# Another order of the steps on ScalarE and GpSimd in the preparation of an attention and expert kernel

## The chip, the cores and the metric

The kernel runs on one core of a Trainium2 chip. Each core has five engines with a queue each, worked off in order: TensorE (PE, matrix products and transposes, PEld its weight loads), VectorE (DVE), ScalarE (ACT), GpSimd (POOL) and SyncE (SP, here only DMA). They wait for each other by semaphores. The metric is the device time of one execution in microseconds (us); the kernel before takes 1030.34 us (median of three runs, 1029.09 to 1030.43).

## The reference

One layer of cross attention and one layer of experts, each with a residual connection:

```python
x = x + xattn(ctx, layernorm(x), mask)      # x 2048 x 256, ctx 1601 x 192
x = x + experts(layernorm(x))               # 8 experts, the best 2 of each row

# xattn: 4 heads of 64
xn = layernorm(ctx) * g + b;  ln = layernorm(latents) * g2 + b2
q  = ln @ Wq.T
kv = concat([xn @ Wkv.T, ln @ Wlkv.T])      # keys of the context, then of the latents
qn, kn = rmsnorm(q) * SCALE, rmsnorm(k)     # per head
out = softmax(where(mask, qn @ kn.T, -max)) @ v @ Wo.T + bo
```

The latents are the normalized rows of x, so the 29 key tiles of 128 rows are 13 tiles of context (1601 rows, padded) and 16 latent tiles.

## The kernel before

The change is in the preparation. It takes the 29 tiles one after another through a pipeline written by hand in each engine's queue; no scheduler stands behind it, and the order of calls in the code is the order on the engine. Constants: `NC` 13 context tiles, `NT` 16 latent tiles, `NK` 29 tiles. A step s works on several tiles at once (`s.back(k)` is tile s-k). Each engine has a function `pro` (two for TensorE and ScalarE's halves `a`, `b`, `c`, `q`):

- VectorE (line 946): `xn` normalizes tile s+1 (L943); `ss` sums the squares of tile s-2 per head (L953); the low part of the keys of tile s-4 goes into `S1` (L958, shown as S<-bK,S); then `rn` (L965, L968) from `nrm`, and with it `qn` (L974, latent tiles only) and `knat` of tile s-2 (L979), both read from `bA`. Statistics of the latent rows (L920, L925) are computed between the steps of context tiles 4 to 9.
- TensorE (line 1328): transposes `xn` of tile s into `bX` (L1333), projects tile s-1 into `bA` (queries and keys, L1345), transposes `qn` of tile s-17 (L1357), projects tile s-1 into `bV` (L1362), and transposes the keys `knat` of tile s-3 into `bK` (L1373). The projection into `bA` waits for `knat` of the tile two before, because the bank is used again. The key transposes wait for `S2` and `S1` of the tile before (semaphores `s2` and `klo`).
- ScalarE (line 672), in this order: part `b` squares `bA` of tile s-2 into `bSq` (L679); part `c` copies the keys of tile s-4 into `S2` (L685); part `b` takes the root `nrm` of tile s-2 (L690) and copies `V` (L696); part `a` writes `xT` of tile s with the scale and bias of `cols` (L705); part `q` writes `QT` of tile s-18 (L714).
- GpSimd (loop over t): clears a part of `S2` of a later tile (L475), adds the bias to the rows of x (`x_bias`), and copies the high parts of the keys of tile t-2 into `S1` (`keys_hi`, L492). In its iteration t = 28 it first clears `Q2` with two memsets (L517, L519).

When all tiles are through, TensorE waits for the memsets of `Q2` (`q20`), then forms pieces of 464 scores for the row maxima of the first unit (L1402) in six banks, and VectorE reduces each into `mpart` (L1042). After 32 of them the attention units start, 16 in all, and behind them routing and experts. The first loads on ScalarE's queue are four small ones of `cols` and two of the context weights `wc`, beside the large loads that SyncE issues.

Of the kernel before, what the change touches and what calls it, by code (L numbers as in the profile page):

```python
# [4 lines left out]
F32 = mybir.dt.float32  # L5
# [5 lines left out]
ACT = mybir.ActivationFunctionType  # L11
AX = mybir.AxisListType.X

P = 128
TOK, DIM = 2048, 256
CTX, CIN = 1601, 192
H, D = 4, 64
# [3 lines left out]
NK = NC + NT  # L21
# [108 lines left out]
def build(nc, x, ctx_in, mask, ln_x_g, ln_x_b, ln_l_g, ln_l_b, qn_g, kn_g, w_lat, w_ctx, wo_t, bo,  # L130
# [7 lines left out]
    def sb(name, shape, dt=F32, at=stack):  # L138
        return at.enter_context(nc.sbuf_tensor(name, shape, dt))

    def bank(name, n=1, at=stack):
        return at.enter_context(nc.psum_tensor(name, [P, n, 512], F32))

    with stack:
        names = {}

        def sem(name):

            if name not in names:
                names[name] = stack.enter_context(nc.semaphore(name))  # L150
            return names[name]
# [5 lines left out]
        cols = sb("cols", [P, 8], at=small)  # L157
# [104 lines left out]
        wc = sb("wc", [P, 2, 2 * DIM], at=t0)  # L262
        xT = sb("xT", [P, 2, 2, P], at=t0)
# [12 lines left out]
        ss = sb("ss", [P, 2 * H], at=t0)  # L276
        nrm = sb("nrm", [P, 2 * H], at=t0)
# [7 lines left out]
        Q1, Q2 = QQ[:, :, 0, :], QQ[:, :, 1, :]  # L285
# [17 lines left out]
        bX = [bank(f"bX{i}", at=ph) for i in range(2)]  # L303
# [155 lines left out]
        def _(pool):  # L459
# [13 lines left out]
            def rest_zero(lo, hi):  # L473

                pool.memset(S2[D:P, :, lo * P:hi * P].bitcast(F32), 0.0).then_inc(sem("s20"), 1)  # L475

            def k_mask(t):
                if t >= 2:
                    pool.wait_ge(sem("kT_mm"), t - 1)
                pool.wait_ge(sem("mcol"), 3)  # L480
                pool.tensor_copy(knat[:, t % 2, :, D + 1], mcol[:, t:t + 1].to_broadcast([P, H]))\
                    .then_inc(sem("kmask"), 1)

            def x_bias(t):
                if t >= 2:
                    pool.wait_ge(sem(f"xb_st{t % 2}"), 16 * (t // 2))
                pool.tensor_tensor(xbs[:, t % 2, :], V[:, NC + t, :], bob[:], ALU.add).then_inc(sem("xb"), 1)

            def keys_hi(t):

                pool.wait_ge(sem("s2"), t + 1)
                pool.tensor_copy(S1[0:D, :, t * P:(t + 1) * P], S2[0:D, :, t * P:(t + 1) * P].bitcast(F32))\  # L492
                    .then_inc(sem("s1"), 1)
# [8 lines left out]
            for t in range(NK + 2):  # L502
                if t < NC + 2:
                    k_mask(t)
                    pool.wait_ge(sem("kmask"), t + 1)
                if t + 4 < NK:
                    rest_zero(t + 4, t + 5)
                    pool.wait_ge(sem("s20"), t + 2)
                if t == 3:
                    pool.wait_ge(sem("c_bo"), 16)  # L510
                    pool.wait_ge(sem("x_in"), 16)
                if 3 <= t < 3 + NT:
                    x_bias(t - 3)
                    pool.wait_ge(sem("xb"), t - 2)
                if t == NK - 1:
                    pool.wait_ge(sem("v_mm"), NK)
                    pool.memset(Q2[D:P, :, :].bitcast(F32), 0.0).then_inc(sem("q20"), 1)  # L517
                    pool.wait_ge(sem("q20"), 1)
                    pool.memset(Q2[D:D + 2, :, :].bitcast(F32), 1.0).then_inc(sem("q20"), 1)  # L519
                    pool.wait_ge(sem("q20"), 2)  # L520
                if t >= 2:
                    keys_hi(t - 2)
                    pool.wait_ge(sem("s1"), t - 1)

            NZ = len(POOL_SUMS)

# [130 lines left out]

        @block.scalar
        def _(act):
            for n, g in enumerate((ln_x_g, ln_x_b)):  # L660
                for k in range(2):
                    r = min(P, CIN - k * P)
                    act.dma_start(cols[0:r, 2 * n + k:2 * n + k + 1],
                                  g[k * P:k * P + r].rearrange("(p a) -> p a", a=1)).then_inc(sem("cols"), 16)
            act.dma_start(wc[0:P, 0, :], w_ctx[0:P, :]).then_inc(sem("wc_in"), 16)
            act.dma_start(wc[0:CIN - P, 1, :], w_ctx[P:CIN, :]).then_inc(sem("wc_in2"), 16)

            def deviations(lo, hi, src, n, name):
                act.wait_ge(sem("bn"), n)
                act.activation(sda[:, lo:hi], src, ACT.Sqrt, bias=eps[:, 0:1]).then_inc(sem(name), 1)  # L670

            def pro(s, a, b, c, q=0):
                if b:
                    t = s.back(2)
                    lo = 0 if b == 'l' else DIM
                    act.wait_ge(sem("qk_mm"), t.v + 1)
                    if not (t.i is None and t.off < 1):
                        act.wait_ge(sem("ss"), t.v)
                    act.activation(bSq[:, 0, lo:2 * DIM], bA[t.par][:, 0, lo:2 * DIM], ACT.Square)\  # L679
                        .then_inc(sem("sq"), 1)  # L680
                if c:
                    c_ = s.back(4)
                    act.wait_ge(sem("kT_mm"), c_.v + 1)
                    act.wait_ge(sem("s20"), 1 if s.i is None and c_.v < 4 else c_.back(2).v)
                    act.copy(S2[0:A, :, bass.ds(c_.v * P, P)],  # L685
                             bK[0:A, 0, :].rearrange("p (h c) -> p h c", h=H)).then_inc(sem("s2"), 1)
                if b:
                    lo = 0 if b == 'l' else H
                    act.wait_ge(sem("ss"), t.v + 1)
                    act.activation(nrm[:, lo:2 * H], ss[:, lo:2 * H], ACT.Sqrt, scale=1.0 / D)\  # L690
                        .then_inc(sem("nrm"), 1)
                if b:
                    act.wait_ge(sem("v_mm"), t.v + 1)
                    if b == 'l':
                        act.wait_ge(sem("xb"), t.back(NC).v + 1)
                    act.copy(V[:, bass.ds(t.v, 1), :].rearrange("p a d -> p (a d)"), bV[t.par][:, 0, 0:DIM])\  # L696
                        .then_inc(sem("v_cp"), 1)
                if a:
                    act.wait_ge(sem("xT_mm"), s.v + 1)
                    if not (s.i is None and s.off < 2):  # L700
                        act.wait_ge(sem("v_mm"), s.v - 1)
                    for k in range(2):
                        r = P if (k == 0 or a == 'l') else CIN - P
                        g0 = 0 if a == 'c' else 4
                        act.activation(xT[0:r, s.par, k, :], bX[s.par][0:r, 0, k * P:(k + 1) * P], ACT.Identity,  # L705
                                       scale=cols[0:r, g0 + k:g0 + k + 1], bias=cols[0:r, g0 + 2 + k:g0 + 3 + k])\
                            .then_inc(sem("xT"), 1)
                if q:
                    q_ = s.back(5 + NC)
                    act.wait_ge(sem("gs"), 1)  # L710
                    act.wait_ge(sem("qT_mm"), q_.v + 1)
                    if not b:
                        act.wait_ge(sem("v_cp"), NK)
                    act.activation(QT[:, :, bass.ds(q_.v * P, P)],  # L714
                                   bV[s.par][:, 0, DIM:2 * DIM].rearrange("p (k c) -> p k c", k=2),
                                   ACT.Identity, scale=gT[:, 0:1]).then_inc(sem("qT"), 1)

            lo, hi = CTX_LOADS[0]
            deviations(lo, hi, mvs[:, lo:hi, 1], hi, "sd_c")
            act.wait_ge(sem("cols"), 64)  # L720
            for t in range(2):
                pro(Step(None, t), 'c', 0, 0)
            deviations(hi, NC, mvs[:, hi:NC, 1], NC, "sd_c")
            for t in range(2, NC):
                pro(Step(None, t), 'c', 'c', t >= 4)
                if t == X_SD_AT:
                    deviations(NC, NK, mvs[:, NC:NK, 1], NK, "sd_l")
                if t == X_SD_AT + 1:
                    act.wait_ge(sem("v2"), 1)
                    deviations(NC, NK, va[:, NC:NK], NK, "sd_l")  # L730
            act.wait_ge(sem("cols_l"), 64)
            for lo, hi, a in ((NC, NC + 2, ('l', 'c', 1)), (NC + 2, NC + 5, ('l', 'l', 1)), (NC + 5, NK, ('l', 'l', 1, 1)),
                              (NK, NK + 2, (0, 'l', 1, 1))):
                run_steps(act, lo, hi, lambda s, a=a: pro(s, *a))
# [134 lines left out]
            for i in range(QB + 1):  # L869
# [5 lines left out]
                k, at = i - 1, (i - 1) // 2 * DIM  # L875
# [834 lines left out]
```

## Time and profile before

| What | Value |
|---|---|
| median of 3 runs | 1030.34 us |
| profiled execution | 1030.43 us, its span 1028.7 us |
| PE busy | 961.2 us, 93% |
| DVE busy | 693.9 us, 67% |
| POOL busy | 593.7 us, 58% |
| ACT busy | 489.0 us, 48% |
| granted TensorE clock | 0.975 of 2.4 GHz |

The busy shares are means over stages with different limits. The preparation lies in the first 113 us, a ninth of the span. In the chain that ended last TensorE has 73% of the span, VectorE 9%, DMA 6%, ScalarE 3% and GpSimd 2%.

### The profile page before, as it was taken

To read this page: it belongs to the slowest core of one execution; us is meant where nothing else is said; L and a number is where in the kernel's file an instruction comes from. 1 tells how busy PE (TensorE), PEld (TensorE's weight loads), DVE (VectorE), ACT (ScalarE), POOL (GpSimd) and SP (SyncE) were. 2 spreads that over 40 slices of the span, in tenths; PEclk is the share of its full clock that TensorE was granted. 3 is DMA by queue.
4 is the path that set the end of the run, shared out by engine and by line. 5 is a ranking of instruction groups with operands and counts; after the bars stand their busy time and mean duration, and the time that the engine had idled before them with its cause. 6 is when DMAs were issued, how large, how long until landed. Compare 5 with 4: busy or idle time off the path is not lost.

```text
span 1028.7 us, 15570 instructions
## 1 busy us (share of the span) xinstructions
PE 961.2 (93%) x4571; PEld 626.4 (61%) x4572; DVE 693.9 (67%) x1353; ACT 489.0 (48%) x782; POOL 593.7 (58%) x497
## 2 busy tenths in 40 slices
PE   5899889999999999999999999999997899999994
PEld 4666445655655565665656556556545687778883
DVE  6988868677677677677686776776786544444441
ACT  4677355455456545565565555555552223223331
POOL 3652347867866667667667666766600355555552
PEclk9999689999999999999999999999997999999997
DMA  6110221211212222122122221221438466753331
GB/s 197 39 39 1 69 69 62 68 57 61 67 62 72 67 71 69 62 67 82 57 72 73 67 67 62 64 81 58 156 128 340 107 156 160 168 127 54 51 54 23
DMA packets 72480, 87.51 MB, mean 85 GB/s; under 512 B 11400, under 2 KB 65609, under 8 KB 71401
## 3 DMA queue, kind: packets, MB, share of 16 engines
q1 hardware_dynamic: 56424, 70.73, 21.1%
q0 software_dynamic: 7488, 10.39, 6.0%
q10 hardware_dynamic: 8512, 5.71, 1.8%
q8 instruction: 28, 0.46, 0.2%
q14 instruction: 28, 0.22, 0.1%
HBM read 50.03 MB, written 36.77 MB: 84 GB/s over the span
## 4 chain that ended last, share of the span: by engine, by line
PE 73%; DVE 9%; DMA 6%; issue 6%; ACT 3%; POOL 2%; ACTq 1%; POOLq 0%; DVEq 0%
PE bPV L1486 21%; PE bM L1402 10%; PE bS L1475 9%; PE bS L1476 8%; PE bA L1345 3%; DVE mpart L1042 2%; DMA out<-ysb,ring_s 2%; PE bV L1362 2%; ACT PT L825 2%; DMA out<-ysb,sidx 2%; PE bT L1417 2%; PE bG L1596 1%; PE bY L1596 1%; PE bY L1598 1%; PE bY L1597 1%
## 5 line engine op out<-in xcount | busy, mean ns | idle before, releaser
L1042 DVE TENSOR_REDUCE mpart<-bM 128x1 f32<-128x464 f32 x490 | 294.2, 634 | 127.0 <-PE bM L1402 125.5
L536 POOL TENSOR_TENSOR acc_p<-acc_p,PT 128x1024 f32<-128x1024 f32 x120 | 302.9, 2524 | 104.2 <-ACT PT L825 100.6
L825 ACT ACTIVATE PT<-bS 128x1024 f32<-128x1024 f32 (+1 forms) x240 | 237.5, 997 | 202.3 <-PE bS L1476 177.8
L1486 PE MATMUL bPV<-PT,V 128*64 128x512 f32 x928 | 230.6, 604 | 0.0
L1475 PE MATMUL bS<-QQ,S 128*128 128x512 f32 x464 | 189.6, 409 | 3.6 <-ACT QQ L746 1.1
L1476 PE MATMUL bS<-QQ,S 128*128 128x512 f32 x464 | 183.7, 396 | 0.0
L1402 PE MATMUL bM<-S,QQ 128*128 128x464 f32 x490 | 172.8, 412 | 7.0 <-DVE mpart L1042 6.9
L1402 PEld LDWEIGHTS bM<-S,QQ 128*128 128x128 f32 x490 | 84.4, 191 | 90.3 <-DVE mpart L1042 70.0
L1486 PEld LDWEIGHTS bPV<-PT,V 128*64 128x64 f32 x928 | 58.7, 136 | 104.4 <-issue 92.9
L1475 PEld LDWEIGHTS bS<-QQ,S 128*128 128x128 f32 x464 | 87.7, 189 | 55.3 <-issue 26.7
L1476 PEld LDWEIGHTS bS<-QQ,S 128*128 128x128 f32 x464 | 87.8, 189 | 14.2
L540 POOL TENSOR_TENSOR wraw<-wraw,whi 128x256 fp32r<-128x256 f32 x96 | 85.0, 886 | 14.3 <-ACT whi L780 14.3
L1074 DVE TENSOR_TENSOR acc_d<-acc_d,PT 128x1024 f32<-128x1024 f32 (+1 forms) x58 | 88.9, 1533 | 0.9 <-ACT PT L825 0.2
L536 POOL TENSOR_TENSOR acc_p<-PT 128x1024 f32<-128x1024 f32 x15 | 38.3, 2554 | 84.4 <-ACT PT L825 84.4
L780 ACT CAST whi<-wraw 128x256 fp32r<-128x256 f32 x96 | 38.6, 402 | 82.2 <-DMA wraw<-w 81.5
L643 POOL DMA_INDIRECT out<-ysb,ring_s x34 | 54.4, 1601 | 36.7 <-POOL ring_s L636 23.0
L1299 DVE TENSOR_TENSOR hs<-hs,bU 128x512 f32<-128x512 f32 x39 | 26.8, 687 | 62.7 <-PE bU L1598 62.7
L887 ACT CAST hTe<-bH 128x512 fp32r<-128x512 f32 x39 | 22.9, 586 | 67.9 <-PE bH L1613 67.9
L619 POOL DMA_INDIRECT xg<-xln_d,ring_g x34 | 34.4, 1012 | 27.1 <-POOL ring_g L615 25.5
L1596 PE MATMUL bY<-W,hTe 128*128 x156 | 47.3, 303 | 1.5 <-DVE hTe L1293 1.5
L1598 PE MATMUL bY<-W,hTe 128*128 x156 | 44.0, 282 | 0.0
L1597 PE MATMUL bY<-W,hTe 128*128 x156 | 44.0, 282 | 0.0
(246 smaller groups left out, 1445.7 us busy)
## 6 DMA issues: line engine op xcount, KB each, us to landing
wraw<-w SPq DMA_DIRECT2D x96, 128.0 KB, 2.4
wsp_d<-whi SPq DMA_DIRECT2D x96, 128.0 KB, 2.3
wsp_d<-wraw SPq DMA_DIRECT2D x96, 128.0 KB, 1.7
W<-wsp_d SPq DMA_DIRECT2D x8, 1536.0 KB, 8.7
W<-wsp_d SPq DMA_DIRECT2D x32, 384.0 KB, 3.4
V<-x SPq DMA_DIRECT2D x1, 2048.0 KB, 12.5
xb_d<-xbs SPq DMA_DIRECT2D x16, 128.0 KB, 1.7
x<-xb_d ACTq DMA_DIRECT2D x12, 128.0 KB, 2.0
```

The source lines that it names most:

```text
L536: pool.tensor_tensor(acc_p[:], one, PT[:, q % NPT, :, :], ALU.add).then_inc(sem("z_p"), 1)
L540: pool.tensor_tensor(wraw[:, n % 2, :].bitcast(F32R), wraw[:, n % 2, :], whi[:, n % 2, :].bitcast(F32), ALU.subtract).then_inc(sem("wsplit ...
L643: pool.indirect_dma_start(out, bass.IndirectOffsetOnAxis(ap=rows, axis=0), ysb[:, s.par, :], None, compute_op=ALU.add)\
L825: act.activation(PT[:, p % NPT, 0:n, :], bS[(w.h + p) % 2][:, 0:n, :], ACT.Exp).then_inc(sem("exp"), 1)
L1042: dve.tensor_reduce(mpart[:, i, g:g + 1], banks[k % len(banks)][:, 0:PIECE], AX, ALU.max)\
L1074: dve.tensor_tensor(acc_d[:, 0:m, :], one, PT[:, q % NPT, 0:m, :], ALU.add).then_inc(sem("z_d"), 1)
L1402: pe.matmul(banks[k % len(banks)][:, 0:PIECE], Q2[:, h % 2, i * P:(i + 1) * P], S2[:, h, g * PIECE:(g + 1) * PIECE], start=True, stop=True ...
L1475: pe.matmul(bS[sl][:, b, :], S1[:, h, c * P:(c + 1) * P], Q1[:, h % 2, :], start=True, stop=False)
L1476: last = pe.matmul(bS[sl][:, b, :], S2[:, h, c * P:(c + 1) * P], Q2[:, h % 2, :], start=False, stop=True)
L1486: last = pe.matmul(bPV[b * D:(b + 1) * D, 0, :], V[:, c, h * D:(h + 1) * D], PT[:, p % NPT, b, :], start=c < 2, stop=c >= NK - 2, skip_gro ...
L1596: pe.matmul(out_ap, st_hi, w[:, s, 0, lo:lo + n], start=first, stop=False)
L1597: pe.matmul(out_ap, st_lo, w[:, s, 0, lo:lo + n], start=False, stop=False)
```

## The change

Three edits; what is computed stays the same. ScalarE issues the two loads of `wc` ahead of the four of `cols`. ScalarE's `pro` has its parts in another order: `a` (xT) stands first, then the square, the key copy, V and QT, and `nrm` last. On GpSimd the memsets of `Q2` stand behind the loop and no longer in its iteration t = 28.

```diff
 @block.gpsimd
                 if 3 <= t < 3 + NT:
                     x_bias(t - 3)
                     pool.wait_ge(sem("xb"), t - 2)
-                if t == NK - 1:
-                    pool.wait_ge(sem("v_mm"), NK)
-                    pool.memset(Q2[D:P, :, :].bitcast(F32), 0.0).then_inc(sem("q20"), 1)
-                    pool.wait_ge(sem("q20"), 1)
-                    pool.memset(Q2[D:D + 2, :, :].bitcast(F32), 1.0).then_inc(sem("q20"), 1)
-                    pool.wait_ge(sem("q20"), 2)
                 if t >= 2:
                     keys_hi(t - 2)
                     pool.wait_ge(sem("s1"), t - 1)
+            pool.wait_ge(sem("v_mm"), NK)
+            pool.memset(Q2[D:P, :, :].bitcast(F32), 0.0).then_inc(sem("q20"), 1)
+            pool.wait_ge(sem("q20"), 1)
+            pool.memset(Q2[D:D + 2, :, :].bitcast(F32), 1.0).then_inc(sem("q20"), 1)
+            pool.wait_ge(sem("q20"), 2)
 @block.scalar
+            act.dma_start(wc[0:P, 0, :], w_ctx[0:P, :]).then_inc(sem("wc_in"), 16)
+            act.dma_start(wc[0:CIN - P, 1, :], w_ctx[P:CIN, :]).then_inc(sem("wc_in2"), 16)
             for n, g in enumerate((ln_x_g, ln_x_b)):
...
-            act.dma_start(wc[0:P, 0, :], w_ctx[0:P, :]).then_inc(sem("wc_in"), 16)
-            act.dma_start(wc[0:CIN - P, 1, :], w_ctx[P:CIN, :]).then_inc(sem("wc_in2"), 16)
...
             def pro(s, a, b, c, q=0):
+                if a:
+                    act.wait_ge(sem("xT_mm"), s.v + 1)
+                    if not (s.i is None and s.off < 2):
+                        act.wait_ge(sem("v_mm"), s.v - 1)
+                    for k in range(2):
...
+                        act.activation(xT[0:r, s.par, k, :], bX[s.par][0:r, 0, k * P:(k + 1) * P], ACT.Identity,
...
-                if b:
-                    lo = 0 if b == 'l' else H
-                    act.wait_ge(sem("ss"), t.v + 1)
-                    act.activation(nrm[:, lo:2 * H], ss[:, lo:2 * H], ACT.Sqrt, scale=1.0 / D)\
-                        .then_inc(sem("nrm"), 1)
                 if b:
                     act.wait_ge(sem("v_mm"), t.v + 1)
...
-                if a:
-                    act.wait_ge(sem("xT_mm"), s.v + 1)
...
                                    ACT.Identity, scale=gT[:, 0:1]).then_inc(sem("qT"), 1)
+                if b:
+                    lo = 0 if b == 'l' else H
+                    act.wait_ge(sem("ss"), t.v + 1)
+                    act.activation(nrm[:, lo:2 * H], ss[:, lo:2 * H], ACT.Sqrt, scale=1.0 / D)\
+                        .then_inc(sem("nrm"), 1)
```

ScalarE's queue at its start, before. The four small loads are ahead of the weights:

```order
L663 DMA cols<-ln_x_g 128x1
L663 DMA cols<-ln_x_g 64x1
L663 DMA cols<-ln_x_b 128x1
L663 DMA cols<-ln_x_b 64x1
L665 DMA wc<-w_ctx 128x512
L666 DMA wc<-w_ctx 64x512
```

and after:

```order
L659 DMA wc<-w_ctx 128x512
L660 DMA wc<-w_ctx 64x512
L664 DMA cols<-ln_x_g 128x1
L664 DMA cols<-ln_x_g 64x1
L664 DMA cols<-ln_x_b 128x1
L664 DMA cols<-ln_x_b 64x1
```

The two weight loads have moved past all four.

ScalarE's queue in two steps among the latent tiles (bSq the square, S the key copy, QT the scaled queries), before:

```order
L679 ACTIVATE bSq<-bA 128x512
L685 CAST S<-bK 66x4x128
L690 ACTIVATE nrm<-ss 128x8
L696 COPY V<-bV 128x256
L705 ACTIVATE xT<-bX,cols 128x128 x2
L679 ACTIVATE bSq<-bA 128x512
L685 CAST S<-bK 66x4x128
L690 ACTIVATE nrm<-ss 128x8
L696 COPY V<-bV 128x256
L705 ACTIVATE xT<-bX,cols 128x128 x2
L714 ACTIVATE QT<-bV,gT 128x2x128
```

and the same two steps after:

```order
L679 ACTIVATE xT<-bX,cols 128x128 x2
L688 ACTIVATE bSq<-bA 128x512
L694 CAST S<-bK 66x4x128
L700 COPY V<-bV 128x256
L714 ACTIVATE nrm<-ss 128x8
L679 ACTIVATE xT<-bX,cols 128x128 x2
L688 ACTIVATE bSq<-bA 128x512
L694 CAST S<-bK 66x4x128
L700 COPY V<-bV 128x256
L708 ACTIVATE QT<-bV,gT 128x2x128
L714 ACTIVATE nrm<-ss 128x8
```

xT went from the end of a step to its head, nrm from the middle to the end.

GpSimd's queue at the end of the preparation (QQ holds Q2; the casts are `keys_hi`), before:

```order
L475 MEMSET S 64x4x128
L492 CAST S<-S 64x4x128 x4
L517 MEMSET QQ 64x2x512
L519 MEMSET QQ 2x2x512
L492 CAST S<-S 64x4x128 x3
L540 TENSOR_TENSOR wraw<-wraw,whi 128x256 x6
```

and after:

```order
L475 MEMSET S 64x4x128
L492 CAST S<-S 64x4x128 x7
L519 MEMSET QQ 64x2x512
L521 MEMSET QQ 2x2x512
L539 TENSOR_TENSOR wraw<-wraw,whi 128x256 x6
```

The last three copies now stand ahead of the memsets. The queues of TensorE, VectorE and SyncE hold the same instructions in the same order as before.

## Rows read from the trace of the kernel before

**Rows 1.** Windows: us, busy us of each engine, granted clock, DMA share, GB/s
```profile
21.00:46.00 25.00, 20.40 (x106) 14.60 (x104) 23.98 (x80) 14.91 (x47) 14.45 (x29) 1.00 0.11 38
...
61.00:106.00 45.00, 44.80 (x207) 29.12 (x205) 37.77 (x89) 32.73 (x89) 15.79 (x27) 1.00 0.04 12
```

**Rows 2.** Chain that ended last: start us, us, one latent step of TensorE
```profile
61.28 1.72 PE bA L1345 x4
...
64.09 0.44 PE bK L1373 x4
```

**Rows 3.** Timeline, first 20 us: start us, us, engine, line, output<-inputs
```profile
8.60 0.80 ACT L705 ACTIVATE xT<-bX,cols 128x128 f32<-128x128 f32 x2 [1.83 <-DMA cols<-ln_x_b]
...
11.16 0.66 PE L1333 MATMUL bX<-ident,xn 128*128 128x128 f32 x2 [2.96 <-issue]
...
11.86 0.80 ACT L705 ACTIVATE xT<-bX,cols 128x128 f32<-128x128 f32 x2 [2.46 <-PE bX L1333]
12.56 0.30 ACT L670 ACTIVATE sda<-mvs,eps 128x9 f32<-128x9 f32 x1
...
13.56 0.37 ACT L679 ACTIVATE bSq<-bA 128x256 f32<-128x256 f32 x1 [0.71 <-PE bA L1345]
...
14.56 0.38 PE L1333 MATMUL bX<-ident,xn 128*128 128x128 f32 x2
...
15.07 0.42 DVE L979 TENSOR_TENSOR knat<-bA,rn 128x256 f32<-128x256 f32 x1
...
17.04 1.03 PE L1345 MATMUL bA<-wc,xT 128*128 128x256 f32 x4
...
19.20 0.38 PE L1333 MATMUL bX<-ident,xn 128*128 128x128 f32 x2
```

**Rows 4.** Timeline, context tiles: squares, S copies, VectorE's S and key transposes
```profile
19.07 0.37 ACT L679 ACTIVATE bSq<-bA 128x256 f32<-128x256 f32 x1
...
19.40 0.58 ACT L685 CAST S<-bK 66x512 fp32r<-66x512 f32 x1
...
20.02 0.68 DVE L958 TENSOR_TENSOR S<-bK,S 64x512 fp32r<-64x512 f32 x1
...
30.48 0.68 DVE L958 TENSOR_TENSOR S<-bK,S 64x512 fp32r<-64x512 f32 x1
...
31.31 0.60 PE L1373 MATMUL bK<-ident,knat 128*66 128x128 f32 x4 [0.76 <-DVE S L958]
...
41.47 0.68 DVE L958 TENSOR_TENSOR S<-bK,S 64x512 fp32r<-64x512 f32 x1
...
52.00 0.69 DVE L958 TENSOR_TENSOR S<-bK,S 64x512 fp32r<-64x512 f32 x1 [0.26 <-ACT S L685]
```

**Rows 5.** Timeline, latent tiles: VectorE's chain from S to knat
```profile
72.47 0.68 DVE L958 TENSOR_TENSOR S<-bK,S 64x512 f32 x1 [0.17 <-issue]
...
73.02 0.52 POOL L475 MEMSET S<- 64x512 f32 x1
73.19 0.38 DVE L965 TENSOR_SCALAR rn<-nrm 128x8 f32<-128x8 f32 x1
...
73.83 0.61 ACT L679 ACTIVATE bSq<-bA 128x512 f32<-128x512 f32 x1
...
74.18 0.41 DVE L979 TENSOR_TENSOR knat<-bA,rn 128x256 f32<-128x256 f32 x1
...
97.33 0.17 DVE L965 TENSOR_SCALAR rn<-nrm 128x8 f32<-128x8 f32 x1
```

**Rows 6.** Timeline, end of the preparation and start of the row maxima
```profile
106.50 0.95 POOL L519 MEMSET QQ<- 2x1024 f32 x1
...
110.89 1.90 PE L1402 MATMUL bS<-S,QQ 128*128 128x464 f32 x4
...
111.56 0.61 POOL L492 CAST S<-S 64x512 fp32r<-64x512 f32 x1 [1.91 <-ACT S L685]
...
112.78 2.27 DVE L1042 TENSOR_REDUCE mpart<-bS 128x1 f32<-128x464 f32 x4
```

More of the change, by code:

```diff
@@ L672, in pro @@
             def pro(s, a, b, c, q=0):
+                if a:
[3 more added lines that the diff above has]
+                    for k in range(2):
+                        r = P if (k == 0 or a == 'l') else CIN - P
+                        g0 = 0 if a == 'c' else 4
+                        act.activation(xT[0:r, s.par, k, :], bX[s.par][0:r, 0, k * P:(k + 1) * P], ACT.Identity,
+                                       scale=cols[0:r, g0 + k:g0 + k + 1], bias=cols[0:r, g0 + 2 + k:g0 + 3 + k])\
+                            .then_inc(sem("xT"), 1)
                 if b:
@@ L697, in pro @@
                         .then_inc(sem("v_cp"), 1)
-                if a:
-                    act.wait_ge(sem("xT_mm"), s.v + 1)
[L700 to L707, printed above, removed]
                 if q:
```

## The prediction

> **What bounds the kernel now.** I read the slices of the page first: the change touches only the stage before the attention scores, the first 113 us of 1028.7, so everything behind it should move as a block. I then read the windows, the timeline and the chain of waits of that stage. It has three parts. While context tiles are prepared and VectorE still computes statistics (21 to 46 us), VectorE is busy 23.98 of 25 us and TensorE only 20.40 [rows 1]: VectorE sets the pace. In the latent part (61 to 106 us) TensorE is busy 44.80 of 45 us, ScalarE 32.73 [rows 1]: TensorE sets the pace, and it stands at full clock (1.00). At the end the row maxima of the first unit start, one VectorE reduction after another, from 112.78 us [rows 6].
>
> The names of a step, for the sums below. In step s TensorE transposes tile s into bX, projects tile s-1 into bA and bV, and transposes the keys of tile s-3 into bK. ScalarE in step s does, before the change: square of s-2, key copy S of s-4, nrm of s-2, V of s-2, xT of s. After it: xT of s first, then square, S, V, QT, and nrm last.
>
> **What the reordering does.** Before, nothing ahead of xT(s) in ScalarE's step needs anything from TensorE's step s, so ScalarE works on tiles s-2 and s-4 while TensorE is still in step s-1. After, ScalarE's in-order queue stands at xT(s) until TensorE has begun step s and made the transpose; square, S, V and nrm of older tiles, whose inputs were ready long before, stand behind it. Two loops come of that.
>
> *Loop one, one step long.* TensorE's key transposes of step s wait for VectorE's S write of the tile before; the transpose into bX of step s+1 stands behind them on TensorE; now xT, square, S copy and VectorE's S write follow on that. VectorE S to bK: 30.48 to 31.31, 0.83 [rows 4]. bK to bX: 0.44 [rows 2]. bX to xT: 0.38 for the pair at full speed plus the 0.04 between 11.82 and 11.86, so 0.42 [rows 3]. xT to the next ScalarE instruction: 11.86 to 12.56, 0.70 [rows 3]. Square to S copy: 19.07 to 19.40, 0.33; S copy to VectorE's S: 0.62 [rows 4]. Sum 3.34 us a step with context tiles. A latent square lasts 0.61 and not 0.37 [rows 5, 4], so some 0.22 more: 3.56.
>
> *Loop two, two steps long, latent tiles.* TensorE may only project tile s into bA when VectorE has read tile s-2 from it (knat). From bX(s) on: 0.42 + 0.70 + 0.55 (square) + 0.62 (S copy) + 0.72 (VectorE S to rn, 72.47 to 73.19) + 0.99 (rn to knat, 73.19 to 74.18) + 0.41 (knat itself) + 0.15 (to TensorE; as 31.31 less 31.16) = 4.56 us until bA(s) may start [rows 3, 4, 5]. nrm at the end of ScalarE's step comes at about the same time as VectorE's S ends, so it adds nothing. From the start of bA to the next bX are 3.25 us (61.28 to 64.53) [rows 2]. The loop is 7.81 us for two steps, 3.90 a step, against 3.46 (3.25 + 0.21) which TensorE needs now. It exceeds TensorE's own work, so it stalls it.
>
> The rn instruction takes 0.38 us where a GpSimd memset of S starts just before it and 0.17 where none runs [rows 5]. I take 0.38, since the memset follows the S copy after the change as well. The Trainium skill's page "SBUF — State Buffer", section "Who interferes with whom", says that the second of the two, a VectorE instruction in a two-port mode and a GpSimd one, blocks fully until the first is done. The rows agree: rn ends at 73.57, the memset at 73.54. By that rule rn may lose up to the memset's whole length, which is the second rival below.
>
> **The sum, along the timeline.**
> 1. Front. The wc loads are issued ahead of the four cols loads. TensorE's second transpose was released at 11.16 when wc had landed; xT(0) started at 8.60 when cols had [rows 3]. The same six transfers are on the queue, so I take it that the last, now cols, lands at 11.1: xT(0) runs to 11.9, where bA(0) could start at 11.82. That is 0.2 late. The other end: cols land only one transfer later, and 1.1 us are gained. The page "DMA: Bandwidth & Descriptors", section "Queues, rings and completion order", of the Trainium skill says that each DMA engine consumes one queue's descriptors in ring order. By that cols come last; if small transfers could pass wc, the sum would be 1.1 to 1.3 lower. No row here shows them in that order.
> 2. Square(0) ran at 13.56, now behind xT(2): 14.56 + 0.42 + 0.70 + 0.2 = 15.9 [rows 3]. knat(0) follows 1.51 behind, at 17.4, and bA(2), at 17.04 before, waits until 17.4 + 0.42 + 0.15 = 17.96: 0.9 late. bX(4) goes from 19.20 to 20.1, and the first VectorE S from 20.02 to 20.1 + 0.42 + 0.70 + 0.33 + 0.62 = 22.2: 2.2 late.
> 3. Six steps from there, which took 21.45 us (20.02 to 41.47) [rows 4]. That is 3.58 each; VectorE stays the bound, since 3.34 is less. S(6) at 43.65.
> 4. Four steps without statistics, 10.53 us before (41.47 to 52.00), 2.63 each [rows 4]; now 4 x 3.34 = 13.36. S(10) at 57.0, bX(15) at 57.0 + 0.83 + 0.44 = 58.3.
> 5. Into the latent part: bX(16) 58.3 + 3.56 = 61.9; bA(15) 58.3 + 4.56 = 62.9; bX(17) 3.03 later (no qn transpose of 0.22 yet), 65.9; bA(16) 61.9 + 4.56 = 66.4. Before, 61.28 [rows 2]: 5.1 late.
> 6. Twelve more steps to bA(28): 12 x (3.90 - 3.46) = 5.3, less 0.2 for the last tiles, where no memset runs: 10.2 late. From bA(28) the ends of the two orders are alike, as xT is gone from the steps.
> 7. GpSimd. The two memsets of Q2 stood ahead of the last three copies into S1 (106.50 is the second); now behind the last, which ends at 112.17 [rows 6]. 0.95 + 0.06 + 0.95 makes 114.15 on the old clock of events, and TensorE's first piece, at 110.89 before, waits for them. VectorE's first reduction was at 112.78; now 114.3 + 0.6 (a 464-column piece, 0.48 of the 1.90 for four, and the way) = 114.9: 2.1. Four pieces lay ready before and hid 1.9 us of that; this cover is gone. Bounds: 1.4 if the reduction follows the memsets at once, 3.3 if the whole delay of the first piece shows.
>
> Together 10.2 + 2.1 = 12.3 us. The profiled execution took 1030.43 us (1.7 more than its span), the median is 1030.34: forecast 1042.7. Of the hops above each is good to 0.05; loop two has seven in six and a half rounds, so 2 us either way.
>
> **Rivals.**
> - *Loop two does not bind.* If nrm is served early and VectorE's rn chain is shorter than its rows, only loop one acts. bA(16) is then at 61.9 + 3.56 + 0.22 = 65.7, 4.4 late; twelve steps at 3.56 add 1.2; with the tail 7.7: 1038.1. For it: VectorE waits 0.17 to 0.26 us at S today [rows 4, 5], so its chain may be shorter than spaced. Against: the sum of loop two, 7.81, is 0.9 over two steps of TensorE, more than the hops can be wrong.
> - *GpSimd and the loads hurt more.* If rn is held for the memset's whole 0.52 and not for 0.21 [rows 5], 0.31 more in each of 6.5 rounds makes 2; a first context load slowed by the wc transfers beside it I put at 1, an estimate from the 1.1 us that one of those transfers is worth in the first term: 1045.7.
> - *The clock falls.* If TensorE's new gaps of 0.4 us a step led from 2.4 to the 1.2 GHz level, the latent steps would go from 3.46 to near 6.9: +40. Against: with 20.40 of 25 us busy the granted clock stayed at 1.00 [rows 1].
> - *Not slower: TensorE runs ahead of ScalarE.* If bX(s) were done before ScalarE has finished step s-1, xT first would cost nothing, and only gains were left: VectorE's 1.0 us of idle time in rows 1, TensorE's 0.2, and up to 2.6 from wc earlier (11.16 less 8.60). With the tail's 2.1: 1028.7. It needs TensorE ahead by 1.1 us (0.42 + 0.70) at each step; in rows 2 the transpose stands directly behind key transposes that end with the step, and rows 1 leave no spare time.
>
> **How the numbers follow.** Forecast 0.73, loop one alone 0.10, more contention 0.07, the clock 0.03, not slower 0.07 (0.04 of it faster, 0.03 within 0.2%, about what a measurement of this kernel can tell from none, 2 us). Slower by over 0.2% is then 0.93. The forecast's own range is 1040.5 to 1045.5; with the neighbours, 1037.5 to 1046.5.
>
> **What would show it.** In the changed profile: ScalarE waits at xT for TensorE's bX in nearly every step, and the wait for ss at nrm (DVE) shrinks; TensorE in the latent part is busy about 88% and not 99%, with waits for VectorE's knat or S; latent steps 3.9 us apart (3.56 under the first rival, 3.46 if no loop binds); context steps without statistics 3.3 apart; the first reduction into mpart near 125.2, with GpSimd's memset of Q2 just ahead of TensorE's first piece. Everything behind is moved by one amount. It is wrong if the latent steps stay at 3.46, if TensorE is ahead, or if the first piece does not wait for the memsets.

## The result

The changed kernel took 1046.57 us (median of 4 runs, 1045.42 to 1048.57), the kernel before 1030.38 beside it (4 runs, 1029.09 to 1033.71). The ratio is 1.0154, 95% interval 1.0125 to 1.0183: 15.9 us slower (12.9 to 18.9). The forecast of 1042.7 was 3.9 too low, and the median lies 0.07 us above the upper end of the range (1046.5). The profiled execution took 1047.05 us with a span of 1045.2 and a mean granted clock of 0.978 (before 1030.43, 1028.7 and 0.975), so it is 16.6 longer.

Where it went shows at one place. The first reduction into mpart started at 112.78 us [rows 6] and now starts at 128.73: 15.95 late. From there to the end of the span it was 915.92 us and is 916.47. All but 0.6 us of the difference is made in the preparation stage, and what stands behind it moved as a block. In the traces of all kernels of this document that later part takes 914.1 to 917.8 us, so 0.6 is less than it varies by.

The page of the changed kernel says little of this: busy microseconds and share of each engine, then the chain that ended last by engine.

```profile
PE 965.9 (92%) x4571; PEld 626.4 (60%) x4572; DVE 695.8 (67%) x1353; ACT 488.5 (47%) x782; POOL 593.6 (57%) x497
...
PE 71%; DVE 10%; issue 6%; DMA 5%; ACT 4%; POOL 2%; ACTq 1%; POOLq 0%; DVEq 0%
```

A change of 1.6% doesn't show in totals that cover the whole span. The windows of the stage do show it (us from:to, length, busy us of PE, PEld, DVE, ACT, POOL, then granted clock, DMA share, GB/s); the first answers to the first row of [rows 1], the second to its second.

```profile
21.00:46.00 25.00, 19.44 (x98) 13.96 (x98) 23.67 (x75) 14.37 (x43) 13.49 (x27) 1.00 0.09 32
...
61.00:106.00 45.00, 40.27 (x173) 24.75 (x172) 34.34 (x78) 27.71 (x77) 16.43 (x29) 1.00 0.05 18
```

TensorE fell from 44.80 to 40.27 us of work in the same 45 us of latent tiles (89%, forecast about 88%), at a granted clock of 1.00 as before. Every other engine that waits on the steps (VectorE 37.77 to 34.34, ScalarE 32.73 to 27.71) did less too: no engine has become the bound, the loop through all of them has. The waits between 61 and 115 us name it (engine and instruction, what it waited for: us in total, times, longest):

```profile
ACT xT L679 <- PE bX L1332: 20.4, 13, 1.9
...
DVE ss L952 <- ACT bSq L688: 12.2, 14, 1.4
...
PE bA L1344 <- DVE knat L978: 3.5, 9, 0.6
```

ScalarE now waits at xT for TensorE's transpose in every step; in the kernel before no wait of it in this part is for that. TensorE waits for VectorE's knat. Between 19 and 46 us ScalarE waited at nrm for VectorE's ss in the kernel before, as this row of it shows; now it does so for 0.4 us in 2 times:

```profile
ACT nrm L690 <- DVE ss L953: 9.5, 7, 1.7
```

One context step of the changed kernel, from its timeline (start us, us, engine, line, output<-inputs, idle before and releaser). It is loop one, link by link:

```profile
48.79 0.60 PE L1372 MATMUL bK<-ident,knat 128*66 128x128 f32 x4 [0.56 <-DVE S L957]
...
49.23 0.38 PE L1332 MATMUL bX<-ident,xn 128*128 128x128 f32 x2
...
49.65 0.80 ACT L679 ACTIVATE xT<-bX,cols 128x128 f32<-128x128 f32 x2 [1.15 <-PE bX L1332]
...
50.34 0.37 ACT L688 ACTIVATE bSq<-bA 128x256 f32<-128x256 f32 x1
...
50.65 0.58 ACT L694 CAST S<-bK 66x512 fp32r<-66x512 f32 x1
...
51.26 0.68 DVE L957 TENSOR_TENSOR S<-bK,S 64x512 fp32r<-64x512 f32 x1
...
52.09 0.60 PE L1372 MATMUL bK<-ident,knat 128*66 128x128 f32 x4 [0.47 <-DVE S L957]
...
52.53 0.38 PE L1332 MATMUL bX<-ident,xn 128*128 128x128 f32 x2
```

bK to bX 0.44, to xT 0.42, to the square 0.69, to the S copy 0.31, to VectorE's S 0.61, to the next bK 0.83, and so 3.30 from bX to bX. Before, VectorE's S of one step and of the next were 2.63 apart on the mean of four steps [rows 4]; now four steps (44.56 to 57.92) took 13.36, which is the 13.36 of the forecast.

A latent tile, loop two:

```profile
79.24 0.38 PE L1332 MATMUL bX<-ident,xn 128*128 128x128 f32 x2
...
79.74 0.81 ACT L679 ACTIVATE xT<-bX,cols 128x128 f32<-128x128 f32 x2 [1.52 <-PE bX L1332]
...
80.44 0.59 ACT L688 ACTIVATE bSq<-bA 128x512 f32<-128x512 f32 x1
...
80.96 0.58 ACT L694 CAST S<-bK 66x512 f32 x1
...
81.07 0.69 DVE L952 TENSOR_REDUCE ss<-bSq 128x8 f32<-128x512 f32 x1 [0.65 <-ACT bSq L688]
...
81.79 0.68 DVE L957 TENSOR_TENSOR S<-bK,S 64x512 f32 x1
...
82.33 0.52 POOL L475 MEMSET S<- 64x512 f32 x1
...
82.51 0.37 DVE L964 TENSOR_SCALAR rn<-nrm 128x8 f32<-128x8 f32 x1
...
83.50 0.41 DVE L978 TENSOR_TENSOR knat<-bA,rn 128x256 f32<-128x256 f32 x1
...
84.06 1.95 PE L1344 MATMUL bA<-wl,xT 128*128 128x512 f32 x4 [0.27 <-DVE knat L978]
...
87.37 0.38 PE L1332 MATMUL bX<-ident,xn 128*128 128x128 f32 x2
```

From bX to bA are 4.82 us, from bA to the next bX 3.31: 8.13 for two steps, where the forecast had 4.56 and 3.25. The section on the forecast takes the difference apart.

The end of the preparation, which answers to [rows 6]:

```profile
125.27 0.61 POOL L492 CAST S<-S 64x512 fp32r<-64x512 f32 x1 [1.47 <-ACT S L694]
...
125.94 0.95 POOL L519 MEMSET QQ<- 64x1024 f32 x1
...
126.94 0.94 POOL L521 MEMSET QQ<- 2x1024 f32 x1
...
127.94 1.91 PE L1401 MATMUL bS<-S,QQ 128*128 128x464 f32 x4 [3.20 <-POOL QQ L521]
...
128.73 2.28 DVE L1041 TENSOR_REDUCE mpart<-bS 128x1 f32<-128x464 f32 x4 [2.16 <-PE bS L1401]
```

The Q2 memsets stand behind the last S copy of GpSimd, and the first piece waits for the second of them, as forecast.

### The profile page after: what moved, and what is told of

Read it like the earlier page. It is cut to its first block, busy times and chain, and to the rows that moved or that the text cites. A ratio compares the mean times of both kernels' runs of the same rounds, so it can differ in the third digit from the quotient of the medians.

```text
span 1045.2 us, 15560 instructions
## 1 busy us (share of the span) xinstructions
PE 965.9 (92%) x4571; PEld 626.4 (60%) x4572; DVE 695.8 (67%) x1353; ACT 488.5 (47%) x782; POOL 593.6 (57%) x497
## 4 chain that ended last, share of the span: by engine, by line
PE 71%; DVE 10%; issue 6%; DMA 5%; ACT 4%; POOL 2%; ACTq 1%; POOLq 0%; DVEq 0%
PE bPV L1485 20%; PE bM L1401 10%; PE bS L1474 9%; PE bS L1475 8%; DVE mpart L1041 2%; PE bA L1344 2%; DMA xg<-xln_d,ring_g 2%; ACT PT L824 2%; PE bT L1416 2%; PE bG L1595 1%; PE bY L1595 1%; PE bY L1597 1%; PE bY L1596 1%; PE bH L1612 1%; PE bV L1361 1%
## 5 line engine op out<-in xcount | busy, mean ns | idle before, releaser
L539 POOL TENSOR_TENSOR wraw<-wraw,whi 128x256 fp32r<-128x256 f32 x96 | 85.2, 888 | 12.3 <-ACT whi L779 12.3
L1595 PE MATMUL bY<-W,hTe 128*128 x156 | 47.2, 303 | 1.5 <-DVE hTe L1292 1.5
L679 ACT ACTIVATE xT<-bX,cols 128x128 f32<-128x128 f32 (+1 forms) x58 | 23.2, 452 | 45.5 <-PE bX L1332 41.7
L1596 PE MATMUL bY<-W,hTe 128*128 x156 | 44.0, 282 | 0.0
```

What stands on the lines that cost most here:

```text
L539: pool.tensor_tensor(wraw[:, n % 2, :].bitcast(F32R), wraw[:, n % 2, :], whi[:, n % 2, :].bitcast(F32), ALU.subtract).then_inc(sem("wsplit ...
L1595: pe.matmul(out_ap, st_hi, w[:, s, 0, lo:lo + n], start=first, stop=False)
L1596: pe.matmul(out_ap, st_lo, w[:, s, 0, lo:lo + n], start=False, stop=False)
```

## The experiments

All ratios are against the kernel before on the same chip, with 95% intervals; the microseconds are worked out from them with 1030.9. "Latent step" is the distance of bX(17) from bX(28) in the trace over 11: 3.46 us before, 4.08 after. The order of ScalarE's step is written with sq (square), S (key copy), V, xT, QT, nrm; before it is sq, S, nrm, V, xT, QT.

### The three parts, one by one

**e1_act: ScalarE's new order alone, on the kernel before.**

```
             def pro(s, a, b, c, q=0):
+                if a:                       # xT
...
                 if b:                       # sq
...
-                if b:                       # nrm
...
-                if a:                       # xT
...
                 if q:                       # QT
...
+                if b:                       # nrm
```

> The kernel before with the new order of ScalarE's steps alone (xT, square, S, V, QT, nrm); loads and memsets as before. Theory (loops): nearly all of the change, +14 us (12.5 to 15), latent steps 4.0 to 4.1 us apart, first reduction of the row maxima near 126.5 us. Rival (loads and memsets are the main cost): at most +5.

Measured: 1.0135 (1.0119 to 1.0152), +13.9 us. Latent step 4.07; first reduction at 126.98, 14.2 late. Its waits from 61 to 106 us have this row; in the same window the changed kernel has 17.3 us in 11 times too:

```profile
ACT xT L680 <- PE bX L1333: 17.3, 11, 1.9
```

The reordering alone makes nearly the whole loss.

**e2_pool: only the two memsets of Q2 behind GpSimd's loop.**

```
-                if t == NK - 1:
-                    pool.wait_ge(sem("v_mm"), NK)
-                    pool.memset(Q2[D:P, ...
...
                     pool.wait_ge(sem("s1"), t - 1)
+            pool.wait_ge(sem("v_mm"), NK)
+            pool.memset(Q2[D:P, ...
```

> The kernel before with the memsets of Q2 behind the loop alone. Theory: the first reduction goes from 112.8 to 114.9 and all behind it with it, +2.1 us (1.4 to 2.6). Rival: the four pieces that lay ready hid it and the row maxima catch up, below +0.5.

Measured: 1.0032 (1.0018 to 1.0046), +3.3 us (1.9 to 4.7). Latent step 3.46, untouched. Its timeline at the end:

```profile
113.94 0.94 POOL L521 MEMSET QQ<- 2x1024 f32 x1
...
114.93 1.91 PE L1401 MATMUL bS<-S,QQ 128*128 128x464 f32 x4 [3.20 <-POOL QQ L521]
...
115.72 2.28 DVE L1041 TENSOR_REDUCE mpart<-bS 128x1 f32<-128x464 f32 x4 [2.15 <-PE bS L1401]
```

From bA(28), at 103.54, to the first reduction are 12.18 us; before 10.38, from 102.40 to the 112.78 of [rows 6]. By these two traces the memsets cost 1.8 us. But 10.38 is the odd one: in the nine other kernels whose memsets stay in the loop this stretch takes 9.94 to 10.02, and in the changed kernel 12.25. By those the memsets cost 2.2 here. In this execution the rest of the span was 1.9 us longer as well. That part takes 914.1 to 916.5 us in the ten kernels with the memsets in the loop and 916.3 to 917.8 in the four with them behind it, so they may cost something there too; no row shows how.

**e3_loads: only the wc loads ahead of the cols loads.**

```
+            act.dma_start(wc[0:P, 0, :], ...
+            act.dma_start(wc[0:CIN - P, 1, :], ...
             for n, g in enumerate((ln_x_g, ln_x_b)):
...
-            act.dma_start(wc[0:P, 0, :], ...
-            act.dma_start(wc[0:CIN - P, 1, :], ...
```

> The kernel before with the wc loads ahead of the cols loads alone. Theory (queue order): xT(0) moves from 8.6 to about 10.5, bA(0) from 11.6 to 11.4, a difference of -0.3 to +0.3 us in the time. Rival (wc early feeds TensorE): bA(0) more than 1 us earlier and the time 1 us less.

Measured: 0.9999 (0.9988 to 1.0010): nothing. The load order costs and gains nothing that can be told, since bA(0) needs both cols and wc whichever comes last: xT(0) starts at 10.83 and not 8.60, bA(0) at 11.69 and not 11.61. The three parts add to 13.9 + 3.3 - 0.1 = 17.1, against 15.9 (12.9 to 18.9) for all together.

### Which place in ScalarE's order it is

Four kernels, each the kernel before with another order. Together they tell the position of xT, which waits for the current step of TensorE, from the position of nrm.

**e4_nrm_last: sq, S, V, xT, QT, nrm.**

```
-                if b:                       # nrm, behind S
...
                 if b:                       # V
...
                 if q:                       # QT
...
+                if b:                       # nrm
```

> The kernel before with nrm alone moved to the end of ScalarE's step (square, S, V, xT, QT, nrm). Theory: square and S no longer stand behind bX, so loop one is gone; nrm does stand behind it, and loop two is 0.49 + 0.70 + 0.36 + 0.24 + 1.08 + 0.56 + 3.31 = 6.74 us in two steps, under TensorE's 6.92: latent steps stay at 3.46, time within 1 us of before. Rival (the late nrm is the cost, not xT at the head): latent steps near 4.1, +12 us.

Measured: 1.0029 (1.0017 to 1.0042), +3.0 us; latent step 3.60. It was a miss for my theory by number, though it leaves the rival (nrm as the cause of the 14) no room. The timeline of one step shows what I had left out:

```profile
83.40 0.60 PE L1373 MATMUL bK<-ident,knat 128*66 128x128 f32 x4
...
84.21 0.58 ACT L685 CAST S<-bK 66x512 f32 x1 [1.03 <-PE bK L1373]
...
84.70 0.37 ACT L691 COPY V<-bV 128x256 f32 x1
...
84.96 0.81 ACT L700 ACTIVATE xT<-bX,cols 128x128 f32<-128x128 f32 x2
...
86.01 0.21 ACT L715 ACTIVATE nrm<-ss 128x8 f32<-128x8 f32 x1
...
86.26 0.17 DVE L965 TENSOR_SCALAR rn<-nrm 128x8 f32<-128x8 f32 x1 [0.60 <-ACT nrm L715]
```

S is itself a waiting instruction. Before the change ScalarE waited at it for TensorE's bK, 11.7 us in 14 times between 61 and 106 us:

```profile
ACT S L685 <- PE bK L1373: 11.7, 14, 1.0
```

With nrm at the end, V and both xT stand between S and nrm, and nrm starts 2.61 us behind bK. The loop is bK to S 0.81, S to xT 0.75, xT to nrm 1.05, nrm to knat 1.12 and knat to bA 0.56, 4.29 in all, with 2.88 from bA (87.69) to the bK two steps behind the first (90.57): 7.17 for two steps, 3.59 a step against 3.60 measured.

**e5_xt_head: xT, sq, S, nrm, V, QT.** nrm is served early, xT stays at the head.

```
+                if a:                       # xT
...
                 if b:                       # sq
...
                 if b:                       # V
...
-                if a:                       # xT
```

> The kernel before with xT moved to the head of ScalarE's step and nrm left behind the S copy (xT, square, S, nrm, V, QT). Theory: rn waits for VectorE's S write and not for nrm, so the early nrm gains nothing: latent steps 4.0 to 4.1 us apart, +13 to +15 us. Rival (the late nrm is the cost): latent steps 3.46, within 2 us of before.

Measured: 1.0135 (1.0111 to 1.0159), +13.9 us; latent step 4.08. With nrm back in its place nothing is regained: nrm has no part in the loss while xT leads.

**e6_sq_first: sq, xT, S, V, QT, nrm.** One instruction of older work ahead of xT.

```
                 if b:                       # sq
...
+                if a:                       # xT
...
                 if c:                       # S
...
-                if a:                       # xT
```

> The kernel before with the order square, xT, S, V, QT, nrm: the square is ahead of the wait for bX, S and nrm behind it. Theory, with the hops of the changed kernel: loop one 0.83 + 0.44 + 0.49 + 0.70 + 0.62 = 3.08 us; loop two 0.49 + 0.70 + 0.62 + 0.72 + 1.08 + 0.56 + 3.31 = 7.48 us, latent steps 3.74 apart; +6 us (4 to 8). Rival (whatever stands behind xT costs the same once anything does): +13.

Measured: 1.0055 (1.0039 to 1.0072), +5.7 us; latent step 3.77, TensorE busy 43.41 of 45 us. The forecast from the links (3.74, +6) came out. The square alone, let past xT, gives back 8 of 14 us.

**e7_s_first: sq, S, xT, V, QT, nrm.** Both ahead.

```
                 if b:                       # sq
...
                 if c:                       # S
...
+                if a:                       # xT
...
-                if a:                       # xT
```

> The kernel before with the order square, S, xT, V, QT, nrm: only V, QT and nrm wait for bX. Theory: loop one gone; loop two 0.49 + 0.70 + 0.26 + 0.36 + 0.24 + 1.08 + 0.56 + 3.31 = 7.00 us, latent steps 3.50 apart (3.46 before): +1 us (0 to 2). Rival: +6 or more, if xT anywhere ahead of nrm is enough.

Measured: 1.0035 (1.0021 to 1.0048), +3.6 us; latent step 3.60 and not 3.50. It is e4_nrm_last again, 1.0029 and 1.0035 with the same step, though xT stands two places further ahead: once square and S are let past, the place of xT costs nothing by itself, and the 0.14 us that remain belong to the late nrm. So the step goes from 4.08 (all old work behind xT) to 3.77 (square let past) to 3.60 (S too) to 3.46 (nrm early as well).

### GpSimd's share

**e8_clears: the changed kernel with all of GpSimd's clears of S2 ahead of its loop.**

```
+            for t in range(6):
+                rest_zero(t + 4, t + 5)
...
+            for t in range(6, NK - 4):
+                rest_zero(t + 4, t + 5)
+            pool.wait_ge(sem("s20"), NK - 3)
...
-                if t + 4 < NK:
-                    rest_zero(t + 4, t + 5)
-                    pool.wait_ge(sem("s20"), t + 2)
```

> The changed kernel with GpSimd's 25 memsets of S2 all done ahead of the loop (6 before and 19 behind the mask copy), nothing else. Theory: rn lasts 0.17 and not 0.38 in the latent steps, 0.2 less in each of 6.5 rounds of loop two: 1.4 us less than the changed kernel, so +15 against before; latent steps 3.95 apart. Rival (rn's length is hidden or has another cause): no difference to the changed kernel, +16.

Measured: 1.0144 (1.0127 to 1.0161), +14.8 us; latent step 4.06. The changed kernel had 15.9 (12.9 to 18.9), so a gain can't be told. In its timeline, rn in an early and in a late latent step, and what GpSimd does beside the early one:

```profile
66.28 0.72 POOL L487 TENSOR_TENSOR xbs<-V,bob 128x256 f32<-128x256 f32 x1
...
66.44 0.59 DVE L966 TENSOR_SCALAR rn<-nrm 128x8 f32<-128x8 f32 x1
...
83.06 0.17 DVE L966 TENSOR_SCALAR rn<-nrm 128x8 f32<-128x8 f32 x1
```

rn takes 0.17 us where nothing runs beside it, as forecast, but in the early steps another GpSimd instruction, x_bias, has moved into the place of the memset. It starts 0.16 us before rn and ends at 67.00, and rn ends at 67.03. That is the rule named in the forecast (the Trainium skill, "SBUF — State Buffer", section "Who interferes with whom"), now with a second instruction as the holder: the later of the two stands until the first is done, 0.59 instead of 0.17 us. Taking one holder away passes the pair to the next. In the later steps, where nothing holds rn, the step is shorter as the theory has it: 32.02 us from bA at 84.40 to bA(28) at 116.42, against 32.42 in the changed kernel (84.06 to 116.48). In the five steps before, most of them with x_bias beside rn, it is longer: 20.36 (from 64.04) against 20.12 (from 63.94). The two nearly cancel.

**e9_xlate: the kernel before with x_bias eight tiles later.**

```
-                if 3 <= t < 3 + NT:
-                    x_bias(t - 3)
-                    pool.wait_ge(sem("xb"), t - 2)
+                if 11 <= t < 11 + NT:
+                    x_bias(t - 11)
+                    pool.wait_ge(sem("xb"), t - 10)
```

> The kernel before with GpSimd's x_bias eight iterations later (t = 11 to 26 and not 3 to 18), nothing else. Theory (VectorE sets the pace of the context steps with statistics, and its xn there lasts 0.79 and not 0.37 us when x_bias runs beside it): six steps 0.35 us shorter, 2 us less (-1 to -2.5). Rival (VectorE's step is set by something else, or the longer rn at the latent tiles costs it again): 0.

Measured: 1.0000 (0.9988 to 1.0011). A miss. Of the six context steps with statistics, xn took 0.76 to 0.79 us in three and now takes 0.65 in those, and not its 0.36, since GpSimd's key copy (L492) starts 0.07 us before it there. The six steps took 20.64 us (20.65 to 41.29) for 21.45, so 0.8 of the expected 2 is in the trace; the first reduction is 0.6 earlier (112.19), and a difference of that size can't be told in the time.

### Taking the loop away, the new order kept

If xT first costs what TensorE's transpose is late, an early transpose must give it back.

**f1_ahead: the changed kernel, with TensorE transposing tile s+1 right behind bA(s-1), one step early.**

```
+            def ahead(n, a):
+                pe.wait_ge(sem("ln"), n.v + 1)
...
+                        last = pe.transpose(bX[n.par]...
+                last.then_inc(sem("xT_mm"), 1)
...
-                if a:
-                    pe.wait_ge(sem("ln"), s.v + 1)
...
+                if a:
+                    ahead(s.back(-1), a)
```

> The changed kernel with TensorE's transposes one step earlier: bX of tile s+1 right behind the projection of tile s-1 into bA, ahead of V and the key transposes. ScalarE's order, loads and memsets stay as in the changed kernel. Theory (the cost is the wait for bX): the transpose is done 1.5 us before ScalarE comes to xT; loop one does not pass through bX any more, loop two is 0.22 + 0.86 + 0.44 + 0.22 us shorter, 8.2 - 1.7 = 6.5, under TensorE's 6.92: latent steps 3.46 apart, only the tail (+2 to +3) and the front (0 to +1) are left: +3 us against before (1.5 to 4.5). Rival (ScalarE's work in that order is too long by itself): latent steps stay above 3.8, +12.

Measured: 1.0078 (1.0059 to 1.0097), +8.0 us; latent step 3.80 where I expected 3.46. Half is given back, and the wait row of 61 to 106 us says who has the other half:

```profile
ACT xT L679 <- PE bV L1364: 16.2, 12, 1.7
```

xT of tile s also overwrites the buffer of tile s-2, which TensorE reads for its V projection until the end of step s-1. That wait had been hidden behind the later one for bX, and took its place.

**f2_best: the kernel before, with the order of e1_act, the early transpose and x_bias later.** The edits are those of e1_act, f1_ahead and e9_xlate.

> ScalarE's new order and TensorE's transposes one step earlier, loads and memsets as in the kernel before, and x_bias eight iterations later. Theory: no loop through bX, no late memsets, shorter context steps: 1 to 3 us less than before. Rival (the new order of ScalarE costs something even with bX ready): 0 to +3.

Measured: 1.0052 (1.0035 to 1.0069), +5.4 us; latent step 3.82. A miss, for the cause just named.

**g1_three: the order of e1_act, the early transpose, and three buffers of xT.** The steps of ScalarE and TensorE are written out, since three buffers don't go with a loop over pairs of steps.

```
-         xT = sb("xT", [P, 2, 2, P], at=t0)
+         xT = sb("xT", [P, 3, 2, P], at=t0)
...
-                    if not (s.i is None and s.off < 2):
-                        act.wait_ge(sem("v_mm"), s.v - 1)
+                    if s.v > 2:
+                        act.wait_ge(sem("v_mm"), s.v - 2)
...
+                if a:
+                    ahead(s.back(-1), a)
```

> ScalarE's new order, TensorE's transposes one step earlier, and three buffers of xT and not two (ScalarE then waits for V of tile s-3 and not s-2), with the steps of ScalarE and TensorE written out and not in a loop; loads and memsets as in the kernel before. Theory (all of the cost is ScalarE's queue standing at xT, first for bX, then for V of s-2): neither wait is left, the chain of knat is 0.81 + 1.34 + 1.08 + 0.56 = 3.8 us from a key transpose to the second projection behind it, where TensorE needs 3.9: latent steps 3.46 to 3.5 apart, time within 2 us of before (e1_act was 14 above). Rival (the order itself lengthens VectorE's chain): steps of 3.7 or more, +4 or more.

Measured: 1.0001 (0.9990 to 1.0011), +0.1 us. Latent step 3.44. That is not shorter than before: with the transposes a step early, the first of the eleven distances still lies ahead of the qn transposes. From bA(16) to bA(28) both kernels take 41.28 us. The window of 61 to 106 us, columns as above:

```profile
61.00:106.00 45.00, 45.00 (x209) 29.52 (x208) 38.45 (x91) 33.49 (x89) 16.52 (x28) 1.00 0.05 15
```

and its wait at xT in the same stretch:

```profile
ACT xT L680 <- PE bX L1332: 8.1, 12, 1.0
```

With the very order of ScalarE that cost 13.9 us in e1_act, TensorE is busy all of the 45 us and the loss is gone. ScalarE still waits at xT, but at most 1.0 us and for a transpose that no longer depends on its own step. This is the strongest evidence that the order costs by the waits that it puts older work behind, and not by itself. Writing the steps out is part of this kernel and was not run alone. The Trainium skill, "Perfetto Trace Analysis", section "Optimization Strategy", says that the same gap repeated on the engine that should be saturated can mean too few buffers for the next tile. That holds here for the half that f1_ahead left: 3.80 there, 3.82 in f2_best and 3.44 with the third buffer, the other differences of the three kernels aside. No kernel of these beat the kernel before.

## Why the forecast was right, and where it was short

The sign, the place, the wait and the two loops came out; the size was 3.7 us short at the first reduction, 12.3 against 15.95. By the forecast's own steps, beginning with the front in the timeline of the changed kernel:

```profile
7.47 1.09 PE L1332 MATMUL bX<-ident,xn 128*128 128x128 f32 x4 [7.47 <-DVE xn L942]
...
10.54 1.49 ACT L679 ACTIVATE xT<-bX,cols 128x128 f32<-128x128 f32 x4 [3.85 <-DMA cols<-ln_x_b]
...
11.39 2.08 PE L1344 MATMUL bA<-wc,xT 128*128 128x256 f32 x4 [2.84 <-ACT xT L679]
...
13.26 1.91 PE L1361 MATMUL bV<-wc,xT 128*128 128x256 f32 x4
...
22.70 0.68 DVE L957 TENSOR_TENSOR S<-bK,S 64x512 fp32r<-64x512 f32 x1
```

1. *Front, terms 1 and 2.* cols did land last: TensorE's second transpose, which stands behind the wait for wc, follows the first at once (7.47), and xT(0) waits for cols until 10.54, where 11.1 was forecast. The Trainium skill ("DMA: Bandwidth & Descriptors", section "Queues, rings and completion order") says that each DMA engine takes one ring's descriptors in order, and these rows agree with it. The same section says that completion need not follow the order of issue, so the forecast's "by that cols come last" doesn't follow from the page; the rows show it for these six loads. bA(0) starts at 11.39 and was at 11.61 before: 0.2 early and not 0.2 late. Yet the first VectorE S is at 22.70, where 22.2 was forecast: +0.5. The first two projections take 2.08 and 1.91 us; they took 1.92 and 1.41 before. That the change sets these durations isn't shown: see the last section.
2. *Six steps with statistics, term 3.* 21.86 us for 21.45: +0.4. VectorE is busy 23.67 of the 25 us of the window above, and remains the bound.
3. *Four context steps, term 4.* 13.36 us for 13.36. Loop one is right; that the two agree to the hundredth is luck, as the four steps are 3.30 to 3.40 long.
4. *Into the latent part, term 5.* bX(15) is at 59.41 (58.3), bX(17) at 67.04 (65.9), bA(16) at 67.89 (66.4): 0.6 more than what the terms above brought. Another 0.16 is my reading: I compared with bA(16) at 61.28 in the chain [rows 2], and its first matmul in the timeline starts at 61.12.
5. *Twelve latent steps, term 6.* This is the step that failed. From bA(16) to bA(28) are 48.59 us, 4.05 each, and were 41.28; the loss is 7.3, where I had 5.1. The kind of loop is right, its length was mis-sized: 8.13 us in two steps and not 7.81. The missing link stands in the latent rows above. I went from the square to VectorE's S by way of the S copy alone, 0.55 + 0.62 = 1.17. But the square also releases ss on VectorE, 0.63 behind it, and S stands behind ss in VectorE's own queue for another 0.72: 1.35 (80.44 to 81.79). Before the change ss ran beside the S copy and cost nothing there. The rest is small: bX to xT 0.50 and not 0.42, bA to bX 3.31 and not 3.25; knat to bA is 0.56 as forecast. Together 0.32 a loop, 1.9 in six; the steps before were 3.44 and not 3.46 on these twelve, and the 0.2 that I took off for the last tiles didn't come.
6. *Tail, term 7.* From bA(28) to the first reduction are 12.25 us (116.48 to 128.73) and were 10.38: +1.9 for 2.1. Against the 10.02 of e1_act, which has the same order of ScalarE, it is 2.2.

The sum: 12.3 + 0.5 + 0.4 + 0.6 + 0.16 + 2.2 - 0.2 = 16.0. The rest of the span adds 0.6.

The rivals. *Loop two does not bind*: refuted by the latent step of 4.08, above its 3.56, and by knat as TensorE's releaser. *GpSimd and the loads hurt more*: rn stays at 0.37 beside the memset, not the 0.69 of that rival, and e3_loads shows nothing for the loads; its figure, 1045.7, is nearer to the result than mine for another cause. *The clock falls*: 1.00 throughout the latent part with TensorE 89% busy. *TensorE ahead*: it isn't as the kernel stands; g1_three makes it so, with a third buffer and the steps written out besides, and then the time is that of the kernel before.

What stays open: where between 1.9 and 4.7 us the Q2 memsets lie when alone, as only 2.2 of it is seen in the stretch to the first reduction; what the clears of S2 cost by themselves, since x_bias took their place in part; and the 0.6 us behind the first reduction.

## What to carry to other kernels

In an in-order queue, put the instruction that waits for the current step's producer behind every instruction whose inputs are already there; each one put behind it can join a loop through the producer (here 3.46 to 4.08 us a step, and 3.77 with only the square let past). To price such a loop, walk it through each engine's queue and count also what the walked instruction releases there ahead of the next link, as ss stood ahead of S; and look for the second wait hidden under the first before removing it, since a producer one step early gave back half and only the third buffer gave back the rest.

## What the runs showed of the hardware

The first projections run at different speeds in executions of the same front. Two rows of TensorE's timeline of the kernel before:

```profile
13.32 1.41 PE L1362 MATMUL bV<-wc,xT 128*128 128x256 f32 x4
...
14.78 1.03 PE L1345 MATMUL bA<-wc,xT 128*128 128x256 f32 x4
```

and the same two of e2_pool, which has the same order up to there:

```profile
13.73 1.91 PE L1361 MATMUL bV<-wc,xT 128*128 128x256 f32 x4
...
15.86 1.09 PE L1344 MATMUL bA<-wc,xT 128*128 128x256 f32 x4
```

The first V projection takes 1.41 us in one and 1.91 in the other, the second bA 1.03 and 1.09, with the transpose between them 0.38 and 0.64; the first bA took 1.92 in both. So the slow rate lasted longer in one execution, and the granted clock stood at 1.00 in either. The first VectorE S came at 20.02 in one and 21.16 in the other; 0.4 of that was there before the first projection (11.61 and 12.02). The changed kernel had the long one (1.91), and e9_xlate one between (1.77). The front of a single trace is therefore uncertain by 1 us, and my +0.5 there can't be put down to the change. The runs don't show what sets it.

A small VectorE instruction was stretched by either of two GpSimd instructions that had just begun: rn (128x8) took 0.17 us alone, 0.37 beside a 0.52 us memset that began 0.18 before it, and 0.59 beside a 0.72 us x_bias that began 0.16 before it. In each case it ended with the other's end or just behind it (82.88 and 82.85; 67.03 and 67.00).
